# A graph network's sheaf pass: products and maps in PSUM, two sum banks instead of four

**Trace summary.** One profiled execution on the slowest core, in us unless ns is written; L12 is line 12 of the kernel. 1 busy time (PEld: TensorE's weight loads), 2 busy tenths in 40 slices (PEclk: granted clock), 3 DMA queues, 4 the chain that ended last, 5 costly groups with the idle time before them and its releaser, 6 DMA issues. The chain is left out here.

```text
span 17811.8 us, 225411 instructions
## 1 busy us (share of the span) xinstructions
PE 9484.5 (53%) x45163; PEld 8182.5 (46%) x45164; DVE 7687.4 (43%) x31680; ACT 2411.4 (14%) x5584; POOL 12012.2 (67%) x12407
## 2 busy tenths in 40 slices
PE   2333334333358888854444533333533335788886
PEld 1333333333357777644444433333433334676765
DVE  6333334333333333246666333333233332677777
ACT  0000000000012222210000100000100001555554
POOL 1777775777757777427777477777477772677774
PEclk9555556555557778655555555555555555555555
DMA  2111123111122222201111211112111112222223
GB/s 76 38 26 26 26 25 81 26 26 26 26 31 39 39 40 39 22 20 26 26 26 26 22 26 26 26 26 25 23 26 26 26 26 15 63 60 60 60 60 42
DMA packets 614843, 614.66 MB, mean 35 GB/s; under 512 B 314031, under 2 KB 374612, under 8 KB 614518
## 3 DMA queue, kind: packets, MB, share of 16 engines
q0 software_dynamic: 396752, 438.90, 15.4%
q1 hardware_dynamic: 217766, 171.81, 3.3%
HBM read 531.95 MB, written 77.83 MB: 34 GB/s over the span
## 5 line engine op out<-in xcount | busy, mean ns | idle before, releaser
L550 POOL DMA_INDIRECT gin_rows<-node_table,gin_index_now x5280 | 5017.6, 950 | 2461.1 <-issue 1603.1
L675 PE MATMUL gin_ps<-gin_rows,gin_onehot 128*128 128x64 f32 x10560 | 2593.5, 427 | 3966.7 <-DMA gin_rows<-node_table,gin_index_now 3966.7
L675 PEld LDWEIGHTS gin_ps<-gin_rows,gin_onehot 128*128 128x128 f32 x10560 | 2350.1, 327 | 4227.0 <-DMA gin_rows<-node_table,gin_index_now 3688.7
L550 POOL DMA_INDIRECT rel_rows<-relation_table,rel_index_now x3520 | 3343.0, 950 | 1327.8 <-issue 1067.2
L675 PE MATMUL rel_ps<-rel_rows,rel_onehot 128*128 128x64 f32 x7040 | 1726.0, 427 | 2756.2 <-DMA rel_rows<-relation_table,rel_index_now 2756.2
L675 PEld LDWEIGHTS rel_ps<-rel_rows,rel_onehot 128*128 128x128 f32 x7040 | 1567.0, 328 | 2915.3 <-DMA rel_rows<-relation_table,rel_index_now 2179.3
L601 DVE TENSOR_TENSOR acc<-acc,gin_ps 128x64 f32 x5280 | 1147.2, 217 | 3842.8 <-PE gin_ps L675 3842.6
L1514 POOL DMA_INDIRECT sheaf_rows<-sheaf_table,sheaf_index_now x1760 | 1914.6, 1088 | 541.3 <-issue 518.7
L550 POOL DMA_INDIRECT msgp_rows<-message_table,msgp_index_now x1764 | 1667.9, 946 | 704.0 <-issue 518.9
L601 DVE TENSOR_TENSOR acc<-acc,rel_ps 128x64 f32 x3520 | 763.0, 217 | 2962.8 <-PE rel_ps L675 2962.5
L612 DVE TENSOR_SCALAR gin_onehot<-iota,gin_drel_now,gin_weight_now 128x128 f32<-128x128 f32 x5280 | 1854.6, 364 | 0.2 <-issue 0.2
(11 more groups left out here) (327 smaller groups left out, 13921.8 us busy)
## 6 DMA issues: line engine op xcount, KB each, us to landing
gin_rows<-node_table,gin_index_now POOLq DMA_INDIRECT x5280
rel_rows<-relation_table,rel_index_now POOLq DMA_INDIRECT x3520
sheaf_places<-places SPq DMA_DIRECT2D x110, 512.0 KB
relation_table<-rel_table SPq DMA_DIRECT2D x52, 1024.0 KB, 4.2
msgp_features<-in_features SPq DMA_DIRECT2D x1764, 16.0 KB
msgp_rows<-message_table,msgp_index_now POOLq DMA_INDIRECT x1764
sheaf_rows<-sheaf_table,sheaf_index_now POOLq DMA_INDIRECT x1760
node_table<-mlp_staged SPq DMA_DIRECT2D x52, 128.0 KB, 2.0
```

The costliest lines, as they stand in the source:

```text
L550: nc.gpsimd.indirect_dma_start(out=rows[:, slot * width:(slot + 1) * width], out_offset=None, in_=table, in_offset=bass.IndirectOffsetOnAx ...
L675: ins = nc.tensor.matmul(ps[j % RING][:, u * C:(u + 1) * C], onehot[:, slot, :], rows[:, slot * C:(slot + 1) * C], start=True, stop=True)
```

**Old kernel.**

| what | value |
|---|---|
| time before, median of 3 runs | 17821.11 us (17815.91 to 17824.52) |
| the profiled execution's own time | 17813.63 us |
| its span | 17811.8 us |
| busy: GpSimd, TensorE, VectorE, ScalarE | 12012.2, 9484.5, 7687.4, 2411.4 us |
| granted TensorE clock, mean | 0.551 |

**Computes.**

```python
# per edge e: row -> col; D = 4, H = 16, so a node's row is 4 x 16 = 64 values
Fve = _householder(_mlp(cat_ve, ...))     # 4 x 4, from 6 parameters
Fue = _householder(_mlp(cat_ue, ...))     # 4 x 4
msg = jnp.einsum('eka,ekb,ebh->eah', Fve, Fue, xj.reshape(-1, D, H))
msg = msg * (dis[col] * dis[row])[:, None, None]
agg = jax.ops.segment_sum(msg.reshape(-1, D * H), col, num_segments=n)
```

**Modification.** The products `low_parts` and the maps `both` move from SBUF to two PSUM tensors. To make room, the parameters get one PSUM bank instead of two, and the sums two instead of four. The accumulator additions `add(s - 1, ...)` move from the end of `behind` to its front, and TensorE waits for them one batch sooner. The sum of the four products takes two operations of 512 columns instead of one of 1024, the second of them writing to `high_parts`; the addition into `pair` is split in two.

```diff
@@ -59,7 +59,7 @@
 EPS = 1e-5
 HID = 16
 NPAR = 6
-SHEAF_LINKS = 31 + 2 * 5
+SHEAF_LINKS = 32 + 2 * 6
 TROW = C + 2 * HID
 SPLIT = 3
 
@@ -1454,12 +1454,10 @@
             "p (a b) -> p a b" if len(shape) == 2 else "p (a b c) -> p a b c", **dict(zip("bc", shape[1:])))
         spare, row_f = TILES_P * SPLIT * K2 // 2, mem.row_i[:, :].bitcast(F32)
         cols = shaped(mem.norm, 0, 6, D, F)
-        low_parts = shaped(mem.norm, 6 * D * F, 2, HB * C)
         prods = shaped(row_f, 0, 4, D, F)
         scales = shaped(row_f, 4 * D * F, D, D, B)
         high_parts = shaped(row_f, 4 * D * F + D * D * B, 2, HB * C)
         low_outer, high_outer = shaped(mem.ew, B * C, 2, D * D * B), shaped(mem.typ, B * C, 2, D * D * B)
-        both = [shaped(table, B * C + 2 * D * D * B, D * D, B) for table in (mem.ew, mem.typ)]
         pair = shaped(mem.dst_side, spare, 2, D * D * B)
         halves = shaped(mem.dst_side, spare + 512, 4, 2, F)
         norms = shaped(mem.dst_side, spare + 768, D, F)
@@ -1468,8 +1466,11 @@
         dots = shaped(mem.dst_side, spare + 1152, 2, F)
         pre_ps = ctx.enter_context(nc.psum_tensor(f"{tag}_pre_ps", [P, B * K2], F32))
         back_ps = ctx.enter_context(nc.psum_tensor(f"{tag}_back_ps", [P, GB * P], F32))
-        par_ps = [ctx.enter_context(nc.psum_tensor(f"{tag}_par_ps{j}", [P, 512], F32)) for j in range(2)]
-        sum_ps = [ctx.enter_context(nc.psum_tensor(f"{tag}_sum_ps{j}", [P, 512], F32)) for j in range(4)]
+        par_ps = ctx.enter_context(nc.psum_tensor(f"{tag}_par_ps", [P, 512], F32))
+        sum_ps = [ctx.enter_context(nc.psum_tensor(f"{tag}_sum_ps{j}", [P, 512], F32)) for j in range(2)]
+        low_parts = ctx.enter_context(nc.psum_tensor(f"{tag}_low_ps", [P, 2, HB * C], F32))[:, :, :]
+        both_ps = ctx.enter_context(nc.psum_tensor(f"{tag}_both_ps", [P, 2, D * D, B], F32))
+        both = [both_ps[:, j, :, :] for j in range(2)]
         sem = mem.sems
         weights, set_up, numbered, chain, indices = sem["load"], sem["made"], sem["dve_done"], sem["dve_chain"], sem["index_ready"]
         turned_back, put_back = sem["pe_done3"], sem["act_done5"]
@@ -1568,7 +1569,7 @@
                 act.wait_ge(*upto(widened, s + 3, i))
                 act.wait_ge(*upto(normed, s + 1, i))
                 nc.scalar.activation(par[:, s % 2, :, :].rearrange("p f (m u) -> p u f m", u=B),
-                                     par_ps[s % 2][:, 0:B * 2 * NPAR].rearrange("p (u f m) -> p u f m", u=B, m=2),
+                                     par_ps[:, 0:B * 2 * NPAR].rearrange("p (u f m) -> p u f m", u=B, m=2),
                                      ACT.Copy).then_inc(taken.sem, 1)
 
             def root(s, i):
@@ -1641,13 +1642,13 @@
                 ins.then_inc(turned_back.sem, 1)
 
             def widen(s, i):
-                pe.wait_ge(*upto(taken, s + 1, i))
-                nc.tensor.matmul(par_ps[s % 2][:, 0:B * 2 * NPAR], ones[:, :], b2_sb[:, :], start=True, stop=False,
+                pe.wait_ge(*upto(taken, s + 2, i))
+                nc.tensor.matmul(par_ps[:, 0:B * 2 * NPAR], ones[:, :], b2_sb[:, :], start=True, stop=False,
                                  skip_group_check=True)
                 pe.wait_ge(*upto(put_back, s + 2, i))
                 width = GROUP * 2 * NPAR
                 for g in range(GB):
-                    ins = nc.tensor.matmul(par_ps[s % 2][:, g * width:(g + 1) * width], hidden_turned[:, g * P:(g + 1) * P],
+                    ins = nc.tensor.matmul(par_ps[:, g * width:(g + 1) * width], hidden_turned[:, g * P:(g + 1) * P],
                                            w2_sb[:, :], start=False, stop=True, skip_group_check=True)
                 ins.then_inc(widened.sem, 1)
 
@@ -1658,13 +1659,13 @@
             def add_up(s, h, i):
                 if h == 0:
                     pe.wait_ge(*upto(hot_made, GB * (s + 1), i, GB))
-                for bank in (2 * (s % 2) + h,):
+                for bank in (h,):
                     for g in range(2 * h, 2 * h + 2):
                         _, slots = nc.values_load_multi_w_load_instructions(
                             mem.start_row[0:1, bass.ds(i * (SB * B) + s * B + GROUP * g, GROUP)], engines=[PE_ENGINE], min_val=0,
                             max_val=HB - 1, skip_runtime_bounds_check_because="of eight steps the last is seven tiles on at most")
                         if g == 2 * h:
-                            pe.wait_ge(*upto(added, 2 * s + h + 1, i, 2))
+                            pe.wait_ge(*upto(added, 2 * s + h + 3, i, 2))
                             clear(bank)
                             pe.wait_ge(*upto(message_ready, 2 * BR + 2 * s + h + 1, i, 2))
                         for u in range(GROUP):
@@ -1688,7 +1689,7 @@
             pe.sem_inc(joined.sem, 2)
             pe.sem_inc(turned_back.sem, 1)
             pe.sem_inc(widened.sem, 2)
-            for bank in (2, 3):
+            for bank in range(2):
                 clear(bank).then_inc(used.sem, 1)
             for s in range(2):
                 join(s, 0)
@@ -1709,15 +1710,18 @@
                 dve.wait_ge(*upto(used, 2 * (s + 1) + h + 1, i, 2))
                 dve.wait_ge(*upto(added, 2 * (s + 1) + h + 2, i, 2))
                 columns = mem.acc[:, bass.ds(tile * C, HB * C)]
-                nc.vector.tensor_tensor(columns, columns, sum_ps[2 * (s % 2) + h][:, :], ALU.add).then_inc(added.sem, 1)
+                nc.vector.tensor_tensor(columns, columns, sum_ps[h][:, :], ALU.add).then_inc(added.sem, 1)
 
             def behind(s, i, link):
 
+                for h in range(2):
+                    add(s - 1, h, i)
+                    yield
                 for h in range(2):
                     first = (s % BR) * B + h * HB
                     x = rows[:, first * TROW:(first + HB) * TROW].rearrange("p (u w) -> p u w", u=HB)
                     for b in (2, 3, 0, 1):
-                        if b == 0:
+                        if b == 3:
 
                             dve.wait_ge(*upto(message_ready, 2 * BR + 2 * s + h, i, 2))
                         xb = bc(x[:, :, b * H:(b + 1) * H], 2, D)
@@ -1728,19 +1732,16 @@
                         multiplied = link.n
                         yield
                     dve.wait_ge(*link.upto(multiplied))
-                    nc.vector.tensor_tensor(low_parts, low_parts, high_parts, ALU.add).then_inc(*link.next())
+                    nc.vector.tensor_tensor(low_parts[:, 0, :], low_parts[:, 0, :], high_parts[:, 0, :], ALU.add).then_inc(*link.next())
+                    nc.vector.tensor_tensor(high_parts[:, 1, :], low_parts[:, 1, :], high_parts[:, 1, :], ALU.add).then_inc(*link.next())
                     halved = link.n
                     yield
                     dve.wait_ge(*link.upto(halved))
                     if h == 0:
                         dve.wait_ge(*upto(used, 2 * s, i, 2))
-                    nc.vector.tensor_tensor(messages[s % 2][:, h * HB * C:(h + 1) * HB * C], low_parts[:, 0, :], low_parts[:, 1, :],
+                    nc.vector.tensor_tensor(messages[s % 2][:, h * HB * C:(h + 1) * HB * C], low_parts[:, 0, :], high_parts[:, 1, :],
                                             ALU.add).then_inc(message_ready.sem, 1)
                     yield
-                for h in range(2):
-                    add(s - 1, h, i)
-                    yield
-
             def front(s, i, link, filler):
 
                 p0, p1, p3, p2, p4, p5 = (par[:, s % 2, f, :] for f in range(NPAR))
@@ -1811,7 +1812,8 @@
                 now = link.n
                 fill()
                 dve.wait_ge(*link.upto(now))
-                tensor(pair, low_outer, high_outer, ALU.add)
+                for r in range(2):
+                    tensor(pair[:, r, :], low_outer[:, r, :], high_outer[:, r, :], ALU.add)
                 now = link.n
                 dve.wait_ge(*upto(rooted, s + 1, i))
                 nc.vector.reciprocal(roots[:, :, :], roots[:, :, :]).then_inc(*link.next())
```

**After the run.** About level: a run takes 0.38% more time than it did.

The changed kernel took 17888.49 us (median; 17870.62 to 17890.59), the kernel before 17817.97 us beside it (17801.19 to 17835.5): ratio 1.0038, 95% interval 1.0027 to 1.0049. It is slower by about 70 us.

The account below looks back on a forecast made before the run. Two nearly equal sheaf-pass loops were taken to bind, gathers (22.3 us a batch) and ScalarE with TensorE (21.87 us); 21.87 + 1.5 = 23.35 against 22.33 over 110 batches adds about 112 us: 17933 us, range 17850 to 18020.

Parts of the forecast that it names:

- The message would be 2.8 us late and TensorE 1.4 to 1.5 us: Sheaf pass: six VectorE operations now precede the second half's message, adding 2.8 us; TensorE's sums start 1.4 to 1.5 us later.
- 2.8 - 1.41: Sheaf pass, per batch: 2.8 us of added message delay less the 1.41 us the message had to spare before TensorE's sums.
- VectorE has slack, its operations and its new wait for the sums cost little: VectorE in the sheaf pass: 3.9 us idle before the reciprocal absorbs shorter or split operations and the wait for previous sums.
- The gathers get shorter, but bring little: GpSimd's 16 gathers per batch, 22.3 us: less disturbance by VectorE saves at best 0.45 us a batch, about 50 us.
- The floor of 21.87 us: ScalarE and TensorE loop of the sheaf pass: 21.87 us between square roots in the undisturbed batch, the least a batch could take.
- 17771 us: Whole kernel if the late message cost nothing and freed gathers left 21.87 us a batch; chance of faster 0.12.
- The sum of 23.35 us a batch and 112 us: Sheaf pass: 21.87 + 1.5 = 23.35 us a batch against 22.33, 1.0 us over 110 batches, about 112 us slower.

**Why the prediction was right, and where its sum was off.**

**The main cause.** The accumulator additions were moved to the head of the list of work that VectorE puts between the links of its chain. Every later item slipped two places, the second half's message came out 2.8 us later behind the reciprocal, and TensorE, whose sums had not waited for it, waits 1.5 us in every batch (128.6 us in 87 waits over 2000 us of the pass). With that order alone, in the kernel before, with four sum banks and all in SBUF, the time rose to 17857 us against 17795 (ratio 1.0036), as with the whole change (1.0038). With the changed kernel's additions run together with the first product, so that they take no places, it fell to 17612 us, 1.0% below the kernel before.

**The message would be 2.8 us late and TensorE 1.4 to 1.5 us: right.** The trace shows the message start 3.64 us behind the reciprocal instead of 0.87, and a wait of 1.49 us in the batch read. The spacing of the operations behind the reciprocal, about 0.6 us for 512 elements and 0.33 for 256, was the same with operands in PSUM. By the prediction's own figures the delay is 2.8 - 1.41, or 1.39 us, and its 1.5 a little more than that; the sums also start 0.14 us behind the end of the message, which it left out. But the wait is not all that the late message costs a batch; the rest is in the sum below.

**VectorE has slack, its operations and its new wait for the sums cost little: right.** It now waits 1.90 us for the previous sums in that batch and still 2.44 us for the square root.

**The gathers get shorter, but bring little: right only behind the late message.** 1088 ns became 964. With the message late, putting everything back into SBUF made no difference (1.0037 against 1.0038). With the message early, PSUM was worth 97 us.

**The floor of 21.87 us: wrong.** The prediction took one batch, which it called undisturbed, as the length of the ScalarE and TensorE loop, so that shorter gathers could give back at most 50 us, and 17771 us. The kernel before already had periods of 20.4 us, in the batches behind the end of a body, where the ring had had time to fill; one batch of 21.87 us was no floor. With the message early and the gathers at 968 ns the loop ran at 20.3 us inside a body, 20.71 on average, and the kernel at 17612 us. The list of waits hid it: TensorE waited for a gather 13 times, 13.8 us in all, and still GpSimd's issue alone (1914.6 + 541.3 us over 110 batches is 22.3 us) was the mean period, 22.26 us. So the kernel before was bound by its gathers, and about 1.5 us a batch were to be had. The time went into TensorE's join: from 15600 to 17500 us its four groups took 5.89 us from first to last on average, and 4.40 us with the message early and the shorter gathers, 1.49 us less where the mean period was 1.55 us less. In the batch that the prediction read they took 5.67 us; in the batches of 20.4 us of the same trace, 4.3.

**The sum of 23.35 us a batch and 112 us: too high by 42 us, and near in part by luck.** Inside a body the period is 22.76 us. The sum's 21.87 us was 1.5 us above the 20.3 us at which the loop ran with the message early, and its delay of 1.5 us was only part of the 2.4 us (22.76 against 20.3) that the late message costs beside that kernel. The two errors cancel in part. Of the 2.4 us, TensorE's wait is 1.5, and 0.8 is a join that takes 5.21 us on average instead of 4.40. Against the batch read before, the join did get shorter: from the start of the second half's sums to the next rectify 11.02 us before (16506.19 to 16517.21) and 10.32 after (16514.64 to 16524.96). Across the end of a body 4.3 us come on top once in ten batches, which the sum left out and which the kernel before made good in the batches behind it. Together 23.09 us on average against 22.26, 83 us over 100 periods. And the last nine periods became 18.6 us shorter. There the kernel before stood up to 5.8 us at a time for gathers that had not landed (four waits, 17.4 us in all); the changed kernel, whose GpSimd runs ahead, has no such wait in its list for these batches.

**What stays open.** Why the join's length differs is read from traces and not isolated. TensorE's groups start 1.57, 2.05 and 2.05 us apart before, 1.00, 2.07 and 2.05 after, and 0.90, 1.18 and 2.22 with the early message; the groups are shorter where no wait ahead of them (for gathers before, for the message after) was met late, as if the instructions that fetch tile numbers were then done in advance. That reading is not shown. Nor is it settled why, with everything in SBUF and the early message, the kernel with fewer banks and split additions was faster than before (17709 us against 17795): its gathers were shorter, 1035 ns against 1088, and they bound it. The early additions alone, with places of their own, had brought them to 1065 ns, and fewer banks and the split with that order to 1013, so both the order and one of those two seem to have a part. But those two kernels were held up by the late message and not by their gathers, and neither the banks nor the split was tried alone.

**What to carry to other kernels.**

Where work is woven into the gaps of a dependent chain, moving one item moves the places of all behind it: look first at which item another engine waits for, and put additions that nobody needs soon into places of their own only behind it. A saving on one resource shows only if the loop beside it keeps its length; here the gain of 1% was there and was covered by a message 2.8 us late, which lengthened the loop by 2.4 us. The floor of a loop is no higher than the shortest period that the trace repeats, here 20.4 us and not the 21.9 of a typical batch. And a producer that never idles can bind though its consumer hardly waits by the list: compare its issue time per batch with the period, here 22.3 us with 22.26.

**What the runs showed of the hardware.**

GpSimd's issue of an indirect gather depends on what VectorE does meanwhile. In the kernel before, an issue takes 0.95 us while VectorE is idle and 1.50 us when it begins during VectorE's longest addition, from two SBUF operands:

```profile
16502.41 0.95 POOL L1514 DMA_INDIRECT sheaf_rows<-sheaf_table,sheaf_index_now  x1 [0.30 <-issue]
...
16511.25 1.22 DVE L1731 TENSOR_TENSOR norm<-norm,row_i 128x1024 f32<-128x1024 f32 x1
...
16511.79 1.50 POOL L1514 DMA_INDIRECT sheaf_rows<-sheaf_table,sheaf_index_now  x1 [0.30 <-issue]
```

With the message early and all else equal, products and maps in PSUM gave a mean of 968 ns, in SBUF 1035 ns. The Trainium skill (SBUF — State Buffer, "Who interferes with whom") says that a VectorE instruction with two SBUF inputs contends with a GpSimd instruction that reads SBUF, and one with at most one, outside the 2-port perf modes, does not; the direction of these runs agrees with it.

Each end of a loop body of ten batches cost 4.3 us (27.1 against 22.76 us in the changed kernel), and in the last ten batches, which are written out behind the loop with the loop's index as a constant, seven of the nine periods were 21.9 to 22.2 us instead of 22.76. The Trainium skill (Runtime: NRT & Kernel Launch, "Instruction fetch mechanics") names taken branches as a cause of fetch stalls; no run here isolates it, for either.
